# Rows for each bin at the last scatter, weights from another queue, and a mask added by VectorE

### Which function is being tuned?

```python
def sdpa(q, k, v, causal):
    scores = jnp.einsum('bhqd,bhkd->bhqk', q * scale, k)
    if causal:
        mask = jnp.tril(jnp.ones((q.shape[-2], k.shape[-2]), dtype=bool))
        scores = jnp.where(mask, scores, jnp.finfo(jnp.float32).min)
    p = jax.nn.softmax(scores.astype(jnp.float32), axis=-1)
    return jnp.einsum('bhqk,bhkd->bhqd', p, v)
...
# each row goes through one of two experts, by its token type
gate, up: [256, 688]; down: [688, 256]
```

### Which lines change?

- Each of the ten bins has a `bin_x` tile of its own. SyncE asks for all of a team's bins at once, at the step that holds the team's last scatter. One of these tiles first serves as the input of the key mask.
- The gate and up weights of later bins are issued by ScalarE, behind its last activation of the bin that used the buffer. The down weights stay with SyncE, now issued behind the store of the bin's rows.
- Outputs are stored by SyncE rather than by GpSimd.
- The causal mask is no longer put into PSUM by a matmul. VectorE adds it while it moves the scores from PSUM to `probs`, takes the maximum there, and ScalarE takes the exponentials in place.
- The list `ORDER` is a new one, with the same steps.

```diff
 ORDER = """
...
-q.one:60v turn.fuse:70s turn.cross:51s scores.cross:51 soft.cross:52 rows.mlp:00 soft.cross:53 values.fuse:70
-q.one:61v xn.mlp:00 turn.cross:50s scores.one:60 inv.cross:50 rows.mlp:10 mcT:70 turn.cross:52s nT.mlp:00v soft.one:60
...
-soft.one:61 rows.mlp:20 values.cross:50 soft.one:63 soft.one:62 nT.one:70v inv.one:61 down.mlp:00 xn.mlp:10 inv.one:62
...
+rT.cross:40v kv.one:63s values.cross:40 nT.cross:50v kv.one:61v wo.cross:40 mem:70 xn.fuse:60 kv.one:72s cq.cross:50v
...
+kv.one:73v nT.one:60v kv.one:70s values.fuse:70 rows.mlp:00 scores.cross:51 mcT:70 soft.cross:52 soft.cross:53
+rows.mlp:10 xn.mlp:00 turn.cross:50s q.one:60v inv.cross:50 gate:70 scores.one:60 turn.cross:52s nT.mlp:00s
...
@@ SyncE
-                if kind == "rows":
-
-                    g, j = BINS[q]
-                    m = q % BUFFERS
-                    if q >= BUFFERS:
-                        sp.wait_ge(s_rows_out[q - BUFFERS], 16)
-                    for p in TEAMS[g]:
+                if key in last_cross:
+
+                    team = TEAM[q]
+                    for p in TEAMS[team]:
                         sp.wait_ge(s_scattered[p], 16)
-                    sp.dma_start(bin_x[m][:], rows_in[g][j * P:(j + 1) * P, :]).then_inc(s_rows[m], 16)
-                if kind == "gu" and i == 2 and q + 2 < len(BINS):
-                    products.wait_full(sp, key)
-                    load_expert_gu(q + 2, expert_of(q + 2))
+                    for n, (g, j) in enumerate(BINS):
+                        if g == team:
+                            sp.dma_start(bin_x[n][:], rows_in[g][j * P:(j + 1) * P, :]).then_inc(s_rows[n], 16)
                 if kind == "down":
-                    if q + 2 < len(BINS):
-                        products.wait_full(sp, key)
-                        load_expert_down(q + 2, expert_of(q + 2))
                     products.wait_emptied(sp, key)
                     g, j = BINS[q]
-                    sp.dma_start(rows_out[g][j * P:(j + 1) * P, :], bin_x[q % BUFFERS][:]).then_inc(s_rows_out[q], 16)
+                    sp.dma_start(rows_out[g][j * P:(j + 1) * P, :], bin_x[q][:]).then_inc(s_rows_out[q], 16)
+                    if q + 2 < len(BINS):
+                        load_expert_down(q + 2, expert_of(q + 2))
+                if kind == "ff2" and block == "three":
+
+                    products.wait_emptied(sp, key)
+                    s = slot(block, q)
+                    sp.dma_start(out[q], x[s][:]).then_inc(s_stored[s], 16)
...
@@ TensorE, scores
-                        for e in range(2):
-                            mm(banks[e][:], ident_bf[:], causal[:].unsqueeze(1).to_broadcast([P, GROUP, P]), start=True, stop=False)
                         for c in range(DC):
                             for e in range(2):
                                 rows = slice(32 * (2 * i + e), 32 * (2 * i + e) + 32)
                                 last[e] = mm(banks[e][:, c * 256:(c + 1) * 256], queries[s][rows, c * P:(c + 1) * P],
-                                             keys[s][rows, c * 256:(c + 1) * 256], start=False, stop=(c == DC - 1))
+                                             keys[s][rows, c * 256:(c + 1) * 256], start=True, stop=True)
...
@@ ScalarE
+                    if block == "self":
+
+                        b, h, unit = block_no[block, q], GROUP * i, probs[n % RING]
+                        for j in range(GROUP):
+                            last = nc.scalar.activation(unit[:, j, :], unit[:, j, :], ACT.Exp, bias=minus_max[:, b, h + j:h + j + 1],
+                                                        accum_out=total[:, b, h + j:h + j + 1])
+                        last.then_inc(s_causal, 1)
+                        continue
...
+                    if i == 2 and q + 2 < len(BINS):
+
+                        e = slice(EXPERT[q + 2], EXPERT[q + 2] + 1) if q + 2 in EXPERT else None
+                        if e is None:
+                            act.wait_ge(s_place, 2)
+                            e = bass.ds(act.value_load(which[0:1, q + 2:q + 3], min_val=0, max_val=1), 1)
+                        act.dma_start(expert_gu[q % 2][:].rearrange("p c n -> p (c n)"),
+                                      a["expert_gu"][e].rearrange("o p n -> (o p) n")).then_inc(s_expert_gu[q % 2], 16)
...
@@ VectorE
+                    if block == "self":
+                        before = turn_before(key)
+                        if before is not None:
+                            attended.wait_full(dve, before)
+                        unit = probs[unit_no[key] % RING]
+                        scores.empty(nc.vector.tensor_tensor(unit[:], scores.bank(key)[:].rearrange("p (g n) -> p g n", g=GROUP),
+                                                             causal[:].unsqueeze(1).to_broadcast([P, GROUP, P]), ALU.add), key)
+                        scores.wait_emptied(dve, key)
+                        nc.vector.tensor_reduce(minus_max[:, b, h:h + g], unit[:], AX.X, ALU.max, negate=True).then_inc(s_max, 1)
+                        continue
```

More of the change, by code:

```diff
@@ L62 @@
 ORDER = """
[L63 to L112, removed]
@@ L118 @@
-soft.one:61 rows.mlp:20 values.cross:50 soft.one:63 soft.one:62 nT.one:70v inv.one:61 down.mlp:00 xn.mlp:10 inv.one:62
-turn.one:60s q.one:70s turn.one:61s nT.mlp:10v inv.one:63 q.one:71s turn.one:62v scores.one:70 turn.one:63s
-soft.one:70 kv.one:72v xn.mlp:20 kv.one:73v values.one:60v values.one:61s soft.one:71 inv.one:70 inv.one:71
-scores.one:71 soft.one:73 soft.one:72 nT.mlp:20v wo.one:60 inv.one:73 gu.mlp:10 turn.one:71s xn.one_ff:60 inv.one:72
-gu.mlp:11 rows.mlp:30 turn.one:70v turn.one:73v nT.one_ff:60s gu.mlp:20 turn.one:72s ff1.one:61 values.one:70v
@@ L123 @@
-values.one:71v ff1.one:60 gu.mlp:21 ff2.one:60 xn.self:60 gu.mlp:22 wo.one:70 xn.one_ff:70 nT.self:60s gu.mlp:12
-qkv.self:60 nT.one_ff:70v down.mlp:20 qkT.self:60s ff1.one:71 qkT.self:61 ff1.one:70 scores.self:60 soft.self:60
-xn.mlp:30 soft.self:61 ff2.one:70 down.mlp:10 turn.self:61s xn.self:70 nT.mlp:30s scores.self:61 soft.self:62
-nT.self:70v gu.mlp:30 rows.mlp:40 qkv.self:70 gu.mlp:31 gu.mlp:32 qkT.self:71 soft.self:63 qkv.self:71 rows.mlp:50
-xn.mlp:40 turn.self:62v inv.self:60 qkT.self:70s down.mlp:30 xn.mlp:50 turn.self:60v scores.self:70 nT.mlp:50s
@@ L138 @@
-soft.three:10 soft.three:11 inv.three:10 rows.mlp:60 q.three:11s q.three:01s xn.mlp:60 kv.three:23s turn.three:10s
-scores.three:11 rows.mlp:70 rows.mlp:80 nT.mlp:60s soft.three:13 inv.three:11 soft.three:12 inv.three:13 xn.mlp:70
-q.three:00v inv.three:12 gu.mlp:60 gu.mlp:61 turn.three:11v turn.three:13s kv.three:20v gather.three:20 gu.mlp:62
-nT.mlp:70v turn.three:12s scores.three:00 values.three:11s values.three:10s soft.three:00 inv.three:00 xn.mlp:80
-gu.mlp:70 gu.mlp:71 xn.three:20 scores.three:01 gu.mlp:72 soft.three:02 soft.three:01 nT.three:20v wo.three:10
@@ L143 @@
-inv.three:01 down.mlp:60 q.three:21v xn.three_ff:10 turn.three:01s q.three:20s nT.three_ff:10v rows.mlp:90
-kv.three:43v turn.three:00v inv.three:02 ff1.three:10 ff1.three:11 scores.three:20 soft.three:03 nT.mlp:80v
-turn.three:02v inv.three:03 soft.three:20 soft.three:21 ff2.three:10 gu.mlp:80 xn.mlp:90 turn.three:03s kv.three:40s
-scores.three:21 values.three:01s values.three:00s gather.three:40 nT.mlp:90v inv.three:20 kv.three:42s soft.three:22
-xn.three:40 inv.three:21 wo.three:00 turn.three:21v xn.three_ff:00 nT.three:40v gu.mlp:90 gu.mlp:91 gu.mlp:81
@@ L168 @@
-wo.three:60 xn.three_ff:60 ff2.three:50 nT.three_ff:60s ff1.three:71 ff1.three:60 ff1.three:61 ff2.three:70
-ff2.three:60
+mem:00 mem:10 mem:20 scores.fuse:00 scores.fuse:20 scores.fuse:10 soft.fuse:00 kv.one:13v turn.fuse:00s kv.one:22s
+soft.fuse:10 soft.fuse:20 values.fuse:00 kv.one:11s turn.fuse:10s kv.one:00s mcT:00 kv.one:01s rope:00 values.fuse:10
+gate:00 turn.fuse:20s mcT:10 kv.one:02s values.fuse:20 xn.fuse:00 gate:10 xn.one:00 mcT:20 kv.one:20s kv.one:03s
+xn.fuse:10 gate:20 kv.one:21s xn.one:10 nT.one:00s kv.one:23s kv.one:10s q.one:00s q.one:01s plan:00 nT.one:10s
@@ new lines @@
+scores.one:00 soft.one:00 xn.fuse:20 q.one:10s kv.one:12s scores.one:01 soft.one:01 inv.one:00 xn.one:20 soft.one:02
+inv.one:01 nT.one:20v soft.one:03 turn.one:00v inv.one:02 q.one:11s turn.one:01s inv.one:03 scores.one:10 soft.one:10
+soft.one:11 turn.one:02v inv.one:11 q.one:20s turn.one:03s scores.one:11 soft.one:12 inv.one:10 soft.one:13
+values.one:00v values.one:01v q.one:21v inv.one:13 turn.one:11s inv.one:12 wo.one:00 turn.one:10s turn.one:12v
+scores.one:20 xn.one_ff:00 turn.one:13v nT.one_ff:00v values.one:10s soft.one:20 values.one:11v soft.one:21 ff1.one:01
@@ new lines @@
+wo.one:10 ff1.one:00 xn.one_ff:10 inv.one:20 scores.one:21 nT.one_ff:10s soft.one:22 soft.one:23 ff2.one:00 ff1.one:10
+inv.one:23 inv.one:21 ff1.one:11 inv.one:22 xn.self:00 turn.one:23s nT.self:00s ff2.one:10 xn.self:10 qkv.self:00
+turn.one:21s qkv.self:01 turn.one:20s qkT.self:01 qkT.self:00s turn.one:22v nT.self:10v scores.self:00 values.one:20s
```

(114 more changed lines are left out.)

63 lines of the change are left out of this document (14 added, 49 removed).

### What did one profiled run look like?

How to read it: one execution, slowest core, us unless ns; L and a number is a source line. 1 busy time by engine, 2 the same in 40 slices (tenths; PEclk the granted TensorE clock), 3 DMA queues, 4 the chain that set the end, 5 groups by cost and what they waited for, 6 DMA issues and landing times.

```text
span 704.9 us, 14470 instructions
## 1 busy us (share of the span) xinstructions
PE 683.2 (97%) x5452; PEld 572.3 (81%) x5452; DVE 383.0 (54%) x1000; ACT 396.2 (56%) x1411; POOL 130.4 (18%) x176
## 2 busy tenths in 40 slices
PE   8999999999999999999699998999999999999996
PEld 5788868678897867779598876878989988998886
DVE  1685566786655457776353445765454353634420
ACT  4465547676665485777363445565756545444741
POOL 3132200011332100011220000023222212323310
PEclk9999999999999999999899999999999999999999
DMA  8950000000000000001432741521330100000000
GB/s 296 411 211 1 1 1 8 9 24 24 10 2 0 1 2 15 25 9 23 144 119 96 290 163 51 211 85 36 122 111 16 61 16 23 2 15 18 1 1 23
DMA packets 15429, 47.19 MB, mean 67 GB/s; under 512 B 2049, under 2 KB 10241, under 8 KB 12801
## 3 DMA queue, kind: packets, MB, share of 16 engines
q1 hardware_dynamic: 13056, 42.23, 16.6%
q0 software_dynamic: 1152, 3.15, 1.3%
q10 hardware_dynamic: 1152, 0.88, 0.4%
HBM read 41.54 MB, written 4.72 MB: 66 GB/s over the span
## 4 chain that ended last, share of the span: by engine, by line
PE 82%; DMA 7%; DVE 5%; issue 2%; ACT 1%; SPq 1%; POOL 1%; DVEq 0%; POOLq 0%
PE products L949 18%; PE products L886 14%; PE attended L784 7%; PE products L960 6%; PE products L899 6%; PE attended L807 4%; PE scores L749 3%; PE products L969 3%; PE products L861 3%; DMA bin_x<-rows_in 2%; PE products L864 2%; PE scores L767 2%; PE scores L759 2%; PE products L874 2%; PE attended L815 2%
## 5 line engine op out<-in xcount | busy, mean ns | idle before, releaser
L1016 ACT ACTIVATE probs<-scores,minus_max 128x128 f32<-128x128 f32 x520 | 183.6, 377 | 97.2 <-DVE minus_max L1160 96.4
L1016 ACT ACTIVATION_READ_ACCUMULATOR probs<-scores,minus_max 128x1 f32 x520 | 111.8, 215 | 0.0
L1160 DVE TENSOR_REDUCE minus_max<-scores 128x4 f32<-128x512 f32 (+1 forms) x136 | 87.3, 658 | 44.2 <-PE scores L749 15.9
L659 POOL TENSOR_TENSOR rstd<-var_eps,minus_half 128x1 f32<-128x1 f32 x66 | 37.1, 562 | 381.5 <-DVE var_eps L1082 381.5
L666 POOL TENSOR_TENSOR probs<-probs,inv_total 128x512 f32<-128x512 f32 x64 | 66.6, 1043 | 111.0 <-DVE inv_total L1167 110.3
L784 PE MATMUL attended<-table,probs 128*128 128x128 f32 x520 | 75.9, 275 | 0.6 <-POOL probs L666 0.6
L784 PEld LDWEIGHTS attended<-table,probs 128*128 128x128 f32 x520 | 60.7, 141 | 13.8 <-issue 10.6
L886 PE MATMUL products<-xnT,w_q 128*128 128x128 f32 x512 | 64.4, 281 | 6.6 <-DVE xnT L478 6.2
L886 PEld LDWEIGHTS products<-xnT,w_q 128*128 128x128 f32 x512 | 61.5, 196 | 10.0 <-issue 9.4
L475 ACT ACTIVATE probsT<-attended 128x512 f32<-128x512 f32 (+1 forms) x79 | 45.5, 597 | 32.0 <-PE attended L784 31.6
L886 PE MATMUL products<-xnT,w_ff 128*128 128x128 f32 x512 | 61.4, 276 | 0.1
(11 more groups left out here) (185 smaller groups left out, 1079.3 us busy)
## 6 DMA issues: line engine op xcount, KB each, us to landing
expert_gu<-in_expert_gu SPq DMA_DIRECT2D x10, 1408.0 KB, 7.1
expert_down<-in_expert_down SPq DMA_DIRECT2D x10, 768.0 KB, 4.5
w_ff<-in_one SPq DMA_DIRECT2D x2, 1024.0 KB, 15.1
w_ff<-in_three SPq DMA_DIRECT2D x2, 1024.0 KB, 4.9
bin_x<-rows_in SPq DMA_DIRECT2D x10, 128.0 KB, 2.6
rows_out<-bin_x SPq DMA_DIRECT2D x10, 128.0 KB, 4.4
w_kv<-in_one_kv SPq DMA_DIRECT2D x1, 1024.0 KB, 7.9
w_q<-in_one_q SPq DMA_DIRECT2D x1, 1024.0 KB, 11.1
```

The source lines that it names most:

```text
L659: nc.gpsimd.tensor_tensor(rstd[:, n:n + 1], var_eps[:, n:n + 1], minus_half[:], ALU.pow).then_inc(s_rstd, 1)
L1016: last = nc.scalar.activation(probs[n % RING][:, j, :], scores.bank(key)[:, j * P:(j + 1) * P], ACT.Exp, bias=minus_max[:, b, h + j:h + j ...
L1160: nc.vector.tensor_reduce(minus_max[:, b, h:h + g], scores.bank(key)[:, 0:g * P].rearrange("p (h k) -> p h k", h=g), AX.X, ALU.max, negate ...
```

### What were the times without the change?

| | before |
|---|---|
| median of 3 runs | 706.47 us (703.43 to 706.92) |
| profiled execution | 706.64 us, span 704.9 us |
| TensorE matmul busy | 683.2 us (97%) |
| VectorE busy | 383.0 us (54%) |
| ScalarE busy | 396.2 us (56%) |
| GpSimd busy | 130.4 us (18%) |
| mean transfer rate | 67 GB/s |

### What was expected?

The prediction took TensorE to bound the kernel and summed 7.5 + 6.2 + 1.5 + 2 + 0.5 = 17.7 us off 706.5, so 689 us, with a range of 682 to 700 us.

### Faster or slower?

Run time went down by 3.4%.

The changed kernel takes 681.97 us (median of 4 runs, 681.78 to 682.17), beside 706.69 us for the kernel before (703.43 to 707.96): a ratio of 0.966, with a 95% interval of 0.962 to 0.969, so 24.7 us less. The profiled execution spans 680.0 us, 24.9 us less than before. TensorE's busy time fell from 683.2 to 669.6 us, 13.6 us of that difference; its idle time fell from 21.7 to 10.4 us. VectorE went from 383.0 to 389.8 us, ScalarE from 396.2 to 405.0.

A forecast was written before the change was run, and what follows sets the result against it.

The forecast's parts named there:

- the largest term: TensorE between 335 and 470 us: asking early for a team's rows closes gaps and lifts the clock, 9.7 us in all.
- the mask's term: Causal units: TensorE loses 32 mask matmuls, 7.5 us less; VectorE adds the mask off the path, 21 us more work.
- The first term that failed: Rows asked for ahead of the weights: 6.2 and 1.5 us of TensorE idle plus 2 us of clock, 9.7 us.
- the first gap: TensorE between 335 and 375 us, rows behind expert weights in SyncE's queue: the gap closes, 6.2 us less.
- the second: TensorE between 375 and 470 us: 1.5 us counted of the 2.8 us idle.
- the lower clock: TensorE's granted clock, 0.91 for 40 us and 0.98 for 95 us: some 5 us lost, 2 us counted as gain.
- The second term that failed: Tail of the kernel: storing outputs by SyncE instead of GpSimd gives perhaps 0.5 us, where 5.5 of 45 us are idle.
- The prediction's own counter-argument: Longer causal chain and weights waiting in ScalarE's order open gaps over 0.6 us in 32 units, 20 us: 709 us; slower 0.03.

### Why was the prediction right or wrong?

The direction held, and so did the mechanism of the largest term. The forecast of 689 us was 7 us too high, and the 681.97 us measured lie at the very lower edge of the range of 682 to 700 us. Two terms of the sum were too small, some idle time after 470 us was not in it, and the mask's term came out near its size only through a new list that the sum gave no term.

The main cause of the gain is the order in SyncE's queue. Before, SyncE issued a later bin's gate and up weights only when TensorE had finished with the buffer, and the read of a bin's 128 KB of rows stood behind that issue: it left at 334.02 us and landed 7.00 us later, VectorE stood at it, and TensorE had nothing to do for 6.2 us. The same happened once more at 416.63 us, for 2.8 us. With the early asking for rows alone, put into the kernel before, the kernel took 692.9 us in place of 706.7, 13.8 of the 24.7 us. With only the weights taken off SyncE's queue, and the rows asked for as before, it took 694.1 us beside 705.9. Either cure removes most of the same waiting.

The first term that failed is this one's size. The prediction counted 6.2 us for the first gap, 1.5 of the 2.8 us for the second, and 2 us for the lower clock, 9.7 us in all; 13.8 us were measured. Both gaps closed almost fully (9.0 us of idle between 335 and 470 us became 0.4 us), and there was no reason in the trace to discount the second: its chain shows the same pair, weights issued at 416.05 and rows at 416.63 us. The clock was worth more than the 2 us counted. Behind the first gap the granted clock was 0.50 in the stretch from 342 to 346 us, and 16 matmuls of the query projection took 3.58 us; at full clock 32 of that shape take 3.57 us, so 1.8 us were lost. Behind the second gap eight matmuls of 256 columns took 3.33 us, where 16 of them take 3.46 us at full clock: 1.6 us more. That is 3.4 us. By the Trainium skill, in "TensorE: Matmul & The Clock Gate", Part 1, the array's clock has two levels, 1.2 GHz where it has been idle and 2.4 GHz where it is busy; the trace agrees, with 0.50 behind the gap and 1.00 later. Together 8.6 us of idle and 3.4 us of clock make 12.0 of the 13.8 us. The rest is idle time further on, which the sum put at nothing: between 470 us and the last 45 us TensorE was idle for 2.4 us before and for 0.5 us with the early asking alone. The largest piece of it, a wait of 1.0 us for VectorE near 646 us, is gone in that run; why it went is not shown.

The second term that failed is the outputs, counted at 0.5 us. With the stores put back to GpSimd alone the changed kernel took 685.5 us, 3.5 us more, and the tail behind the last matmul was 5.3 us in place of 2.7. So 2.6 us are shown in the tail; the other 0.9 us come from two of the four runs, at 686.6 and 686.7 us, which no trace explains. The prediction had the 5.5 us of idle of the last 45 us before it and took nearly all of them as fixed. By the Trainium skill, in "DMA: Bandwidth & Descriptors", section "Latency and other measured facts", the first-byte latency of a transfer is about 1 us on GpSimd's path and about 0.6 us on that of SyncE and ScalarE; 0.4 us between them is an estimate from these two figures. The rows agree as far as landing goes (2.1 against 1.7 us), but the tail differs by 2.6 us, and the measurement decides.

The mask's term, 7.5 us, was nearly right in size (7.3 us for mask and list together), in part by luck: it rested on the condition that other items fill TensorE while VectorE adds the mask, and only the new list, which the sum gave nothing, meets it. The prediction's own counter-argument, that the longer causal chain opens new gaps, came true with the old list, at less than its 20 us: there the move of the mask alone cost 8.4 us (697.7 against 689.3 us), with TensorE idle for 10.6 us between 60 and 335 us, most of it waiting for VectorE. And the new list with the mask by TensorE took 707.5 us, 25.6 us more than with VectorE's. The list and the place of the mask pay only as a pair. The new list also moves copies from VectorE to ScalarE (134 of 354 are left to VectorE, before 157), and no run separates that from its order.

The three parts add up: 13.8 us of the rows, 3.5 of the outputs, 7.3 of mask and list make 24.6 of 24.7 us, where the prediction's 9.7, 0.5 and 7.5 made 17.7. That they meet to 0.1 us is luck, as the parts are known to about 1 us: with the old list and TensorE's mask, rows, weights and outputs together took the kernel from 705.9 to 689.3 us, 16.6 us, where 13.8 and 3.5 make 17.3.

### What carries over to other kernels?

An engine that issues transfers in order passes every wait on: look in its queue for a small transfer that is ready but stands behind a large one that waits for a buffer, and issue one of the two earlier or from elsewhere; here either alone brought nearly the whole gain (13.8 and 11.8 us). Count a gap of TensorE, where it is the bound, with the matmuls at half clock behind it (3.4 us behind 9.0 us of gaps here). Where the order of steps was made for one division of the work, change the division and the order together, and test each in the company of the other: a single edit taken back can cost more than the whole change gained (25.6 against 24.7 us).
